# Biases added where PSUM is read, output projections joined with their layer norms, and 14 products ahead of each

## The chip, the cores and the metric

The kernel runs on one core of one Trainium2 chip. The metric is the device time of one execution in microseconds (us).

## The reference

A two-layer post-norm decoder over 2048 tokens of width 256, with 16 heads and a context of 1601 tokens. The change touches the projections and the output products of three of its four attentions: `l0a` (causal, rotary), `l0x` (context, top 64) and `l1a` (self, top 64).

```python
qkv = einsum('bsi,oi->bso', x, w_qkv) + b_qkv      # l0a; l0x and l1a: q @ W.T + b, and so on
q, k = rope(q, cos, sin), rope(k, cos, sin)        # l0a alone
...                                                # scores * 1/4, mask or top 64, softmax, @ v
out = einsum('bsi,oi->bso', o, w_out) + b_out
x = layernorm(x + out)                             # mean and variance over 256, eps 1e-5
```

## The kernel before

All stages run one after the other on one core, each in a block of its own that ends with a barrier of all engines. `project` turns three 256x256 weights on TensorE, then forms q and k transposed in four units (q or k, 128 features each) of up to four chunks of 512 tokens in four PSUM banks; each chunk is two fp32 products and a third one with a single row (bias times ones). With rope there are two such chains per chunk (plain and rotated weights), which VectorE joins with the cos and sin tables. Each unit is then split into three bf16 parts by ScalarE and VectorE in turn and stored. Last, V is formed tile by tile (128 tokens) in two banks that ScalarE empties after its last split. `finish_rows` divides by the softmax sums, turns the result, multiplies by the output weights (again with a bias product) and adds to the tokens; `layer_norm` then runs as a separate block and turns the normed tokens for the next stage. Semaphores set the order: a product waits for its bank, a take for its product.

Of the kernel before, what the change touches and what calls it, by code (L numbers as in the profile page):

```python
# [30 lines left out]
P = 128  # L31
D = 256
# [109 lines left out]
def project(nc, G, A, tag, srcT, nk, wq, wk, wv, bq, bk, bv, rope, mask, V):  # L142
# [3 lines left out]
    with ExitStack() as stack:  # L146
# [3 lines left out]
        bias = s.sb("bias", [1, 3, D])  # L150
        if rope:
# [11 lines left out]
        loaded, turned, w_ready = s.sem("loaded"), s.sem("turned"), s.sem("w_ready")  # L163
        formed, taken, v_formed, v_taken, split, rest_done, stored, masked, v_clear = (
            s.sem(x) for x in ("formed", "taken", "v_formed", "v_taken", "split", "rest_done",
                               "stored0", "masked", "v_clear"))
        stored = [stored, s.sem("stored1")]
        roped, r_chain = s.sem("roped"), s.sem("r_chain")
        n_loads = 6 + (16 if rope else 0) + (1 if mask is not None else 0)
# [3 lines left out]
        W_STEPS = 4 if rope else 1  # L173
        n_w = 3 + (2 * 2 if rope else 0) + (4 if rope else 0)
# [5 lines left out]
        @block.sync  # L180
        def _(sp):
            for i, (w, b) in enumerate(((wq, bq), (wk, bk), (wv, bv))):
                sp.dma_start(w_rows[:, i], w.rearrange("(c p) d -> p c d", p=P)).then_inc(loaded, 16)
                sp.dma_start(bias[:, i], b).then_inc(loaded, 16)
            if rope:
                for g in range(P // DH):
                    sp.dma_start(cos[g * DH:(g + 1) * DH], A["const_rope"][0]).then_inc(loaded, 16)
                    sp.dma_start(sin[g * DH:(g + 1) * DH], A["const_rope"][1]).then_inc(loaded, 16)
            if mask is not None:
                sp.dma_start(maskb[:, 0:nk], mask.bitcast(U8)).then_inc(loaded, 16)  # L190
# [15 lines left out]
        @block.tensor  # L206
        def _(pe):
            pe.wait_ge(loaded, n_loads * 16)
            for i in range(3):
                if i == 2:  # L210
                    pe.wait_ge(w_ready, W_STEPS)
                for ic in range(KC):
                    for oc in range(KC):
                        mm = nc.tensor.transpose(banks[i % 2][:, ic * D + oc * P:ic * D + (oc + 1) * P],
                                                 w_rows[:, i, oc, ic * P:(ic + 1) * P], G.ident[:])
                mm.then_inc(turned, 1)
            pe.wait_ge(w_ready, n_w)
            for n, (u, c) in enumerate(order):
                w, oc = units[u]
                a, m = chunks[u][c]  # L220
                if n >= 4 // per:
                    pe.wait_ge(taken, n - 4 // per + 1)
                for r in range(per):
                    bank = banks[(n * per + r) % 4]
                    wt, bt = (wT, bias) if r == 0 else (wR, biasR)
                    for ic in range(KC):
                        nc.tensor.matmul(bank[:, 0:m], wt[:, w, ic, oc * P:(oc + 1) * P],
                                         src[w][:, ic, a:a + m], start=(ic == 0), stop=False)
                    mm = nc.tensor.matmul(bank[:, 0:m], bt[:, w, oc * P:(oc + 1) * P], G.ones[0:1, 0:m],
                                          start=False, stop=True)  # L230
                mm.then_inc(formed, 1)
            for t, (a, m) in enumerate(kt):
                if t >= 2:
                    pe.wait_ge(v_taken, t - 1)
                for ic in range(KC):
                    nc.tensor.matmul(vbanks[t % 2][0:m, 0:D], srcT[:, ic, a:a + m], wT[:, 2, ic, :],
                                     start=(ic == 0), stop=False)
                nc.tensor.matmul(vbanks[t % 2][0:m, 0:D], G.ones[0:1, 0:m], bias[:, 2, :],
                                 start=False, stop=True).then_inc(v_formed, 1)

        @block.scalar
        def _(act):
            for i in range(3):
                act.wait_ge(turned, i + 1)
                bank = banks[i % 2][:].rearrange("p (c d) -> p c d", c=KC)
                nc.scalar.activation(wT[:, i], bank, ACT.Copy).then_inc(w_ready, 1)
                if rope and i < 2:
                    pair = bank.rearrange("p c (f two) -> p c f two", two=2)
                    out = wR[:, i].rearrange("p c (f two) -> p c f two", two=2)
                    nc.scalar.activation(out[:, :, :, 0], pair[:, :, :, 1], ACT.Copy, scale=-1.0).then_inc(w_ready, 1)  # L250
                    nc.scalar.activation(out[:, :, :, 1], pair[:, :, :, 0], ACT.Copy).then_inc(w_ready, 1)
                    if i == 0:
                        act.wait_ge(loaded, n_loads * 16)
# [3 lines left out]
                    nc.scalar.activation(bo[:, :, 1], bp[:, :, 0], ACT.Copy).then_inc(w_ready, 1)  # L257
            for u, (w, oc) in enumerate(units):
                n = S if w == 0 else nk
                if not rope:  # L260
                    if u >= 2:
                        act.wait_ge(rest_done, 2 * (u - 1))
                    for c, (a, m) in enumerate(chunks[u]):
                        at = (ends[u - 1] if u else 0) + c
                        act.wait_ge(formed, at + 1)
                        nc.scalar.activation(full[:, u % 2, a:a + m], banks[at % 4][:, 0:m], ACT.Copy,
                                             scale=0.25 if w == 0 else 1.0).then_inc(taken, 1)
# [10 lines left out]
            for t, (a, m) in enumerate(kt):  # L278
                act.wait_ge(v_formed, t + 1)
                nc.scalar.activation(V[0:m, t].rearrange("p (h d) -> p h d", h=H),  # L280
                                     vbanks[t % 2][0:m, 0:D].rearrange("p (h d) -> p h d", h=H),
                                     ACT.Copy).then_inc(v_taken, 1)

        @block.vector
        def _(dve):
            if rope:
                dve.wait_ge(loaded, n_loads * 16)
            for u, (w, oc) in enumerate(units):
                n = S if w == 0 else nk
                if rope:  # L290
                    scale = 0.25 if w == 0 else 1.0
                    for c, (a, m) in enumerate(chunks[u]):
                        at = (ends[u - 1] if u else 0) + c
                        dve.wait_ge(formed, at + 1)
                        if at:
                            dve.wait_ge(roped, at)
                        nc.vector.scalar_tensor_tensor(out=part[:, 0, 0:m], in0=banks[(2 * at) % 4][:, 0:m],
                                                       scalar=scale, in1=cos[:, a:a + m], op0=ALU.mult,
                                                       op1=ALU.mult).then_inc(r_chain, 1)
                        nc.vector.scalar_tensor_tensor(out=part[:, 1, 0:m], in0=banks[(2 * at + 1) % 4][:, 0:m],  # L300
                                                       scalar=scale, in1=sin[:, a:a + m], op0=ALU.mult,
                                                       op1=ALU.mult).then_inc(taken, 1)
# [6 lines left out]
                if rope:  # L309
                    dve.wait_ge(roped, ends[u])  # L310
                nc.vector.tensor_tensor(rest[:, 0:n], full[:, u % 2, 0:n], parts[:, u % 2, 0, 0:n],
                                        ALU.subtract).then_inc(rest_done, 1)
                dve.wait_ge(split, 3 * u + 2)
                nc.vector.tensor_tensor(rest[:, 0:n], rest[:, 0:n], parts[:, u % 2, 1, 0:n],
                                        ALU.subtract).then_inc(rest_done, 1)
            dve.wait_ge(v_clear, 1)
            if mask is not None:

                dve.wait_ge(loaded, n_loads * 16)
# [494 lines left out]
def finish_rows(nc, G, A, tag, wo, bo, O_all, den_eps=None):  # L814

    DV = DH + 1
    with ExitStack() as stack:
        s = Scope(nc, stack, tag)
        w_rows, wT = s.sb("w_rows", [P, KC, D]), s.sb("wT", [P, KC, D])
        bias = s.sb("bias", [1, D])  # L820
# [3 lines left out]
        turns = [s.ps(f"turn{b}", [P, CH]) for b in range(3)]  # L824
        banks = [s.ps(f"bank{b}", [P, CH]) for b in range(4)]
        loaded, w_turned, w_ready, inverted, normed, turned, taken, formed, added = (s.sem(x) for x in (
            "loaded", "w_turned", "w_ready", "inverted", "normed", "turned", "taken", "formed", "added"))
        block = stack.enter_context(nc.Block())
        G4 = QT // 4

# [4 lines left out]

        @block.tensor
        def _(pe):
            def weights():
                pe.wait_ge(loaded, 32)
                for ic in range(KC):  # L840
                    for oc in range(KC):
                        mm = nc.tensor.transpose(turns[2][:, ic * D + oc * P:ic * D + (oc + 1) * P],
# [13 lines left out]
            def out(t):  # L856
# [4 lines left out]
                for c in range(KC):  # L861
                    nc.tensor.matmul(bank, yT[:, t, c * P:(c + 1) * P], wT[:, c], start=(c == 0), stop=False)
                nc.tensor.matmul(bank, G.ones[0:1, 0:P], bias[:], start=False, stop=True).then_inc(formed, 1)

            turn(0)
            turn(1)
            weights()
            pe.wait_ge(w_ready, 1)
            for p in range(QT // 2):
                for t in range(2):  # L870
                    out(2 * p + t)
                if p + 2 < QT // 2:
                    turn(p + 2)

        @block.scalar
        def _(act):
# [4 lines left out]

            take(0)
            take(1)
            act.wait_ge(w_turned, 1)
            nc.scalar.activation(wT[:], turns[2][:].rearrange("p (c d) -> p c d", c=KC), ACT.Copy).then_inc(w_ready, 1)
            for p in range(2, QT // 2):
                take(p)

        @block.vector
        def _(dve):  # L890
            den = O_all[:, :, :, DH]
# [1525 lines left out]
```

## Time and profile before

| | value |
|---|---|
| time, median of 3 runs | 8955.28 us (8953.83 to 8968.33) |
| profiled execution | 8971.08 us, span 8969.3 us |
| granted TensorE clock, mean | 0.779 of full speed |
| TensorE busy | 6782.5 us (76%) |
| VectorE busy | 6449.7 us (72%) |
| ScalarE busy | 4457.7 us (50%) |
| GpSimd busy | 3925.8 us (44%) |

The busy shares are averages over stages of different limits. Granted clocks of stretches that the change touches:

| stretch, us from the start | what runs | TensorE busy, us | granted clock |
|---|---|---|---|
| 27 to 152 | `project` with rope, q and k | 100.48 | 0.86 |
| 152 to 176 | its last split, first V tiles | 14.44 | 0.65 |
| 855 to 911 | `finish_rows` of `l0a` | 49.52 | 0.54 |
| 911 to 950 | its end, layer norm, next loads | 21.77 | 0.54 |
| 3434 to 3526 | `finish_rows` and norm of `l0x` | 67.30 | 0.55 |
| 6878 to 6970 | `finish_rows` and norm of `l1a` | 67.02 | 0.55 |

A clock of 0.5 is 1.2 GHz, 1.0 is 2.4 GHz.

### The profile page before, as it was taken

The numbers are of one execution on the slowest core, as the hardware profiler recorded it, in microseconds if no ns is written. First come the engines' busy times: TensorE is split into PE (matmuls) and PEld (weight loads), VectorE is DVE, ScalarE is ACT, GpSimd is POOL, SyncE is SP. The second block draws the span as 40 slices with busy tenths as digits, with TensorE's granted clock in tenths as the row PEclk, the third lists the DMA queues.
The fourth block names the chain that finished last, engine by engine and source line by source line (L and its number), as shares of the span: only waits on it lengthen the run. The fifth ranks groups of instructions, "written<-read, shape, count | busy, mean of one in ns | idle before, by whom it ended". The sixth has DMA issues, their size and how long they took to land. (4 is left out here: it accounts for less than half of the span.)

```text
span 8969.3 us, 158459 instructions
## 1 busy us (share of the span) xinstructions
PE 6782.5 (76%) x31468; PEld 2754.4 (31%) x31468; DVE 6449.7 (72%) x41621; ACT 4457.7 (50%) x8515; POOL 3925.8 (44%) x2595
## 2 busy tenths in 40 slices
PE   7899667675577767999675777776747799999974
PEld 3333223222222224556222222322313322222213
DVE  2664399999999994555499999999996344444424
ACT  1465356664566653111376777776755423332320
POOL 0000145554455541222165666665644045655550
PEclk7899566666666665999677777776766899999996
DMA  2100100000000000000100000000000411111112
GB/s 59 29 21 9 35 5 8 5 8 5 5 8 8 5 5 2 28 21 7 39 5 5 9 9 6 9 6 9 6 5 2 161 32 42 30 42 34 30 41 65
DMA packets 81550, 192.91 MB, mean 22 GB/s; under 512 B 23728, under 2 KB 38062, under 8 KB 77230
## 3 DMA queue, kind: packets, MB, share of 16 engines
q1 hardware_dynamic: 72366, 169.98, 6.9%
q10 hardware_dynamic: 8192, 12.59, 0.6%
q14 instruction: 721, 5.91, 0.2%
q8 instruction: 271, 4.44, 0.2%
HBM read 118.97 MB, written 62.76 MB: 20 GB/s over the span
## 5 line engine op out<-in xcount | busy, mean ns | idle before, releaser
L2059 DVE TENSOR_REDUCE l1xc_part_max<-l1xc_by_query 128x1 f32<-128x512 f32 (+1 forms) x1024 | 560.4, 571 | 757.7 <-PE l1xc_by_query L1918 736.5
L2017 ACT ACTIVATE l1xc_prob<-l1xc_less_max 128x512 f32<-128x512 f32 (+1 forms) x832 | 451.4, 594 | 1007.5 <-PE l1xc_less_max L1932 934.3
L557 PE MATMUL l1ac_by_query<-l1ac_k_stack,l1ac_q_stack 97*128 (+1 forms) x1024 | 420.9, 468 | 692.6 <-ACT keep_xT L652 362.5
L745 DVE MAX8 l1ac_cand<-l1ac_score 128x8 f32<-128x39 f32 (+1 forms) x6656 | 863.8, 193 | 28.7 <-ACT l1ac_score L652 16.8
L557 PE MATMUL l0xc_by_query<-l0xc_k_stack,l0xc_q_stack 97*128 (+2 forms) x1024 | 376.9, 433 | 662.8 <-ACT keep_xT L652 450.3
L527 POOL TENSOR_SCALAR l1ac_lost<-l1ac_score,l1ac_tops 128x2048 bf16<-128x2048 f32 x128 | 695.7, 5435 | 410.8 <-DVE l1ac_tops L764 383.1
L745 DVE MAX8 l1ac_cand<-keep_xT 128x8 f32<-128x39 f32 (+1 forms) x6656 | 863.7, 192 | 4.4
L1880 POOL TENSOR_TENSOR l1xc_total<-l1xc_total,l1xc_prob 128x2048 f32<-128x2048 f32 (+1 forms) x176 | 793.9, 4511 | 71.5 <-POOL l1xc_v_tile L1890 71.2
L745 DVE MAX8 l0xc_cand<-l0xc_score 128x8 f32<-128x31 f32 (+1 forms) x6656 | 801.9, 183 | 28.0 <-ACT l0xc_score L652 15.7
L745 DVE MAX8 l0xc_cand<-keep_xT 128x8 f32<-128x31 f32 (+1 forms) x6656 | 802.3, 182 | 4.4
L527 POOL TENSOR_SCALAR l1ac_lost<-keep_xT,l1ac_tops 128x2048 bf16<-128x2048 f32 x128 | 696.0, 5438 | 242.7 <-DVE l1ac_tops L764 242.7
L527 POOL TENSOR_SCALAR l0xc_lost<-l0xc_score,l0xc_tops 128x1601 bf16<-128x1601 f32 x128 | 554.7, 4334 | 403.0 <-DVE l0xc_tops L764 223.2
L527 POOL TENSOR_SCALAR l0xc_lost<-keep_xT,l0xc_tops 128x1601 bf16<-128x1601 f32 x128 | 554.6, 4333 | 296.9 <-DVE l0xc_tops L764 296.9
L680 ACT ACTIVATE l1ac_prob<-l1ac_less_max 128x512 f32<-128x512 f32 x1024 | 582.2, 589 | 97.7 <-PE l1ac_less_max L573 89.7
L764 DVE MAX8 l1ac_tops<-l1ac_cand 128x8 f32<-128x52 f32 (+4 forms) x2048 | 598.6, 292 | 0.3
L764 DVE MAX8 l0xc_tops<-l0xc_cand 128x8 f32<-128x52 f32 (+4 forms) x2048 | 597.7, 292 | 0.3
L680 ACT ACTIVATE l0xc_prob<-l0xc_less_max 128x512 f32<-128x512 f32 (+1 forms) x832 | 476.6, 590 | 143.1 <-PE l0xc_less_max L573 142.6
L571 PE MATMUL l1ac_less_max<-l1ac_far,l1ac_lost 128*128 128x128 bf16 x4096 | 532.2, 270 | 7.7 <-POOL l1ac_lost L527 4.5
L573 PE MATMUL l1ac_less_max<-l1ac_q_stack,l1ac_k_stack 100*128 (+1 forms) x1024 | 527.0, 515 | 0.0
L571 PEld LDWEIGHTS l1ac_less_max<-l1ac_far,l1ac_lost 128*128 128x128 bf16 x4096 | 366.8, 122 | 491.4 <-issue 422.1
L1309 DVE TENSOR_REDUCE l0ac_part_max<-l0ac_by_query 128x1 f32<-128x512 f32 (+3 forms) x640 | 366.9, 608 | 196.3 <-PE l0ac_by_query L1173 86.1
L1932 PE MATMUL l1xc_less_max<-l1xc_q,l1xc_k 64*128 64x512 f32 (+1 forms) x1664 | 474.7, 647 | 0.0
(461 smaller groups left out, 14669.0 us busy)
## 6 DMA issues: line engine op xcount, KB each, us to landing
l1xc_k<-wide_k SPq DMA_DIRECT2D x32, 400.2 KB, 5.3
moe_w<-in_L_ffn_mlp_w_dram SPq DMA_DIRECT2D x16, 512.0 KB, 4.2
wide_q<-l1xp_full SPq DMA_DIRECT2D x8, 1024.0 KB, 3.9
wide_q_parts<-l1xp_parts SPq DMA_DIRECT2D x16, 512.0 KB, 5.5
l1xc_q_hm<-wide_q_parts SPq DMA_DIRECT2D x32, 256.0 KB, 3.7
l1xc_q<-wide_q SPq DMA_DIRECT2D x32, 256.0 KB, 6.2
wide_sums<-l1xc_o_out ACTq DMA_DIRECT2D x64, 128.0 KB, 2.3
l1xf_num<-wide_sums SPq DMA_DIRECT2D x16, 512.0 KB, 11.6
```

The source lines that it names most:

```text
L527: nc.gpsimd.tensor_scalar(lost[:, i % 8, 0:nk], score[i % 4][:, 0:nk], tops[:, i % 8, TOPK - 1:TOPK], None, ALU.is_lt).then_inc(masked, 1)
L557: nc.tensor.matmul(sA[c % 2][:, 0:w], Qm[0:SHIFT_ROW, bass.ds(at + i * P, P)], Kb[0:SHIFT_ROW, bass.ds(at + a, w)], start=True, stop=True) ...
L571: nc.tensor.matmul(bank[0:w, t * P:(t + 1) * P], lost[:, (4 * c + t) % 8, j * P:j * P + w], far[:], start=(t == 0), stop=False, skip_group ...
L573: nc.tensor.matmul(bank[0:w], Kb[:, bass.ds(at + j * P, w)], Qm[:, bass.ds(at + c * CH, CH)], start=False, stop=True, skip_group_check=Tru ...
L680: nc.scalar.activation(prob[0:w, k % 2, j % 4], yP[y_bank(c, j)][0:w], ACT.Exp).then_inc(y_taken, 1)
L745: seg = nc.vector.max(new[:, j:8 * NSEG:NSEG], score[i % 4][:, a:a + w])
L764: ins = nc.vector.max(some, part)
L1309: nc.vector.tensor_reduce(part_max[:, i % 2, c:c + 1], sA[k % 3][:, 0:seen_keys(i, c)], AX.X, ALU.max).then_inc(a_taken, 1)
L1880: nc.gpsimd.tensor_tensor(total[0:n], total[0:n], prob[0:n, buf(j)], ALU.add).then_inc(added_p, 1)
L1932: nc.tensor.matmul(yP[r][0:n], k32[half, key], q32[half, at], start=False, stop=True).then_inc(y_formed, 1)
L2017: nc.scalar.activation(prob[0:n, buf(j), c], yP[c % 2][0:n], ACT.Exp).then_inc(y_taken, 1)
L2059: nc.vector.tensor_reduce(part_max[:, i % 2, c:c + 1], a_bank(i, c)[:, 0:w], AX.X, ALU.max).then_inc(a_taken, 1)
```

## The change

In `project`, the bias products leave the chains. Eight (with rope) or four one-column products put the q and k biases into columns of one bank, which ScalarE copies to SBUF once; the reader of each bank adds them (ScalarE's take, or VectorE's two rope products, whose scale of 0.25 moves into the weights). V's bias is spread over the partitions once, and VectorE adds it as it takes V, two tiles of it between the two subtractions of the last unit. TensorE waits for the weight loads alone, VectorE for the tables.

```diff
-            pe.wait_ge(loaded, n_loads * 16)
+            pe.wait_ge(loaded, 6 * 16)
...
                     for ic in range(KC):
-                        nc.tensor.matmul(bank[:, 0:m], wt[:, w, ic, oc * P:(oc + 1) * P],
-                                         src[w][:, ic, a:a + m], start=(ic == 0), stop=False)
-                    mm = nc.tensor.matmul(bank[:, 0:m], bt[:, w, oc * P:(oc + 1) * P], G.ones[0:1, 0:m],
-                                          start=False, stop=True)
+                        mm = nc.tensor.matmul(bank[:, 0:m], wt[:, w, ic, oc * P:(oc + 1) * P],
+                                              src[w][:, ic, a:a + m], start=(ic == 0), stop=(ic == KC - 1))
                 mm.then_inc(formed, 1)
+            pe.wait_ge(cols_taken, 3)
...
-            for t, (a, m) in enumerate(kt):
-                act.wait_ge(v_formed, t + 1)
-                nc.scalar.activation(V[0:m, t].rearrange("p (h d) -> p h d", h=H),
-                                     vbanks[t % 2][0:m, 0:D].rearrange("p (h d) -> p h d", h=H),
-                                     ACT.Copy).then_inc(v_taken, 1)
...
+            def take_v(t):
+                m = kt[t][1]
+                dve.wait_ge(v_formed, t + 1)
+                nc.vector.tensor_tensor(V[0:m, t], vbanks[t % 2][0:m, 0:D], v_bias[0:m], ALU.add).then_inc(v_taken, 1)
...
                         nc.vector.scalar_tensor_tensor(out=part[:, 0, 0:m], in0=banks[(2 * at) % 4][:, 0:m],
-                                                       scalar=scale, in1=cos[:, a:a + m], op0=ALU.mult,
-                                                       op1=ALU.mult).then_inc(r_chain, 1)
+                                                       scalar=bias_cols[:, 0, w, oc:oc + 1], in1=cos[:, a:a + m],
+                                                       op0=ALU.add, op1=ALU.mult).then_inc(r_chain, 1)
...
+                if u == len(units) - 1:
+                    dve.wait_ge(cols_taken, 3)
+                    for t in range(2):
+                        take_v(t)
                 dve.wait_ge(split, 3 * u + 2)
...
+            for t in range(2, len(kt)):
+                take_v(t)
             dve.wait_ge(v_clear, 1)
```

In `finish_rows`, GpSimd adds the spread bias to the tokens, and the layer norm's work goes into the same block, group by group of four tiles. TensorE begins with 14 bf16 products of the identity with 512 columns of zeros, into a bank that is overwritten later.

```diff
+        @block.gpsimd
+        def _(pool):
+            pool.wait_ge(spread_set, 1)
+            for t in range(QT):
+                nc.gpsimd.tensor_tensor(G.x_tok[:, t], G.x_tok[:, t], spread[:], ALU.add).then_inc(biased, 1)
...
                 for c in range(KC):
-                    nc.tensor.matmul(bank, yT[:, t, c * P:(c + 1) * P], wT[:, c], start=(c == 0), stop=False)
-                nc.tensor.matmul(bank, G.ones[0:1, 0:P], bias[:], start=False, stop=True).then_inc(formed, 1)
...
+                    mm = nc.tensor.matmul(bank, yT[:, t, c * P:(c + 1) * P], wT[:, c], start=(c == 0), stop=(c == KC - 1))
+                mm.then_inc(formed, 1)
...
+            for _ in range(IDLE):
+                nc.tensor.matmul(banks[3][:], G.identb[:], G.zerob[:], start=True, stop=True)
+            weights()
             turn(0)
             turn(1)
-            weights()
             pe.wait_ge(w_ready, 1)
-            for p in range(QT // 2):
+            for p in range(PAIRS):
                 for t in range(2):
                     out(2 * p + t)
-                if p + 2 < QT // 2:
+                if p + 2 < PAIRS:
                     turn(p + 2)
+                if p % 2 and p >= 3:
+                    turn_back(p // 2 - 1)
+            turn_back(G4 - 1)
...
             for t in range(QT):
+                dve.wait_ge(biased, t + 1)
                 dve.wait_ge(formed, t + 1)
                 nc.vector.tensor_tensor(G.x_tok[:, t], banks[t % 4][:, 0:D], G.x_tok[:, t], ALU.add).then_inc(added, 1)
-    layer_norm(nc, G, A, tag + "n")
+                if t % 4 == 1 and t >= 4:
+                    scale(t // 4 - 1)
+                dve.wait_ge(added, t + 1)
+                nc.vector.bn_stats(bn[:, t], G.x_tok[:, t]).then_inc(stats, 1)
+                if t % 4 == 3:
+                    for k in range(t - 3, t + 1):
+                        dve.wait_ge(stats, k + 1)
+                        nc.vector.bn_aggr(mv[:, k], bn[:, k]).then_inc(agg, 1)
+            scale(G4 - 1)
```

`scale(g)` on VectorE takes the reciprocal of the root and norms four tiles; `turn_back(g)` on TensorE turns those four tiles for the next stage, and ScalarE copies them out.

## Rows read from the trace of the kernel before

**Rows 1.** Timeline of `project` with rope: start us, us, engine, line, operation [idle before]
```profile
49.83 1.97 PE L214 MATMUL l0ap_bank<-keep_ident,l0ap_w_rows 128*128 128x128 f32 x8 [23.46 <-DMA l0ap_sin<-in_const_rope_dram]
...
131.86 0.69 DVE L305 TENSOR_TENSOR l0ap_full<-l0ap_part 128x512 f32<-128x512 f32 x1
132.27 1.12 PE L229 MATMUL l0ap_bank<-keep_ones,l0ap_bias 1*128 1x512 f32 x2
132.58 1.91 ACT L273 ACTIVATE l0ap_parts<-l0ap_full 128x2048 bf16<-128x2048 f32 x1 [13.39 <-DVE l0ap_full L305]
```

**Rows 2.** Timeline of the V tiles in `l1a`'s projection
```profile
4356.07 2.07 PE L236 MATMUL l1ap_vbank<-l1ap_wT,keep_xT 128*128 128x256 f32 x4 [9.34 <-ACT l1a_v L280]
4358.07 1.22 PE L238 MATMUL l1ap_vbank<-l1ap_bias,keep_ones 1*128 1x256 f32 x2
```

**Rows 3.** Timeline of `l0a`'s finish and layer norm, first and last issue
```profile
860.22 0.43 SPq L833 DMA_DIRECT2D l0af_w_rows<-in_L_attn_w_out_dram  x1
...
940.47 0.40 SPq L183 DMA_DIRECT2D l0xp_w_rows<-in_L_xattn_wq_w_dram  x1
```

More of the change, by code:

```diff
@@ L150, in project @@
         bias = s.sb("bias", [1, 3, D])
+        bias_cols = s.sb("bias_cols", [P, 2, 2, KC])
+        v_bias = s.sb("v_bias", [P, D])
         if rope:
@@ L162, in project @@
         vbanks = [s.ps(f"vbank{b}", [P, CH]) for b in range(2)]
[L163 to L167, printed above, removed]
+        cols_bank = s.ps("cols_bank", [P, CH])
+        loaded, r_loaded, m_loaded, turned, w_ready = (s.sem(x) for x in (
+            "loaded", "r_loaded", "m_loaded", "turned", "w_ready"))
+        formed, taken, v_formed, v_taken, split, rest_done, masked, v_clear, cols_formed, cols_taken = (
+            s.sem(x) for x in ("formed", "taken", "v_formed", "v_taken", "split", "rest_done", "masked", "v_clear",
+                               "cols_formed", "cols_taken"))
+        stored = [s.sem("stored0"), s.sem("stored1")]
         roped, r_chain = s.sem("roped"), s.sem("r_chain")
-        n_loads = 6 + (16 if rope else 0) + (1 if mask is not None else 0)
         units = [(w, oc) for w in range(2) for oc in range(KC)]
@@ L172, in project @@
         src = [G.xT, srcT]
-        W_STEPS = 4 if rope else 1
-        n_w = 3 + (2 * 2 if rope else 0) + (4 if rope else 0)
+        SCALE = (0.25, 1.0)
+        W_STEPS = 5 if rope else 1
+        n_w = 1 + 2 * W_STEPS
         per = 2 if rope else 1
@@ L186, in _ @@
                 for g in range(P // DH):
-                    sp.dma_start(cos[g * DH:(g + 1) * DH], A["const_rope"][0]).then_inc(loaded, 16)
-                    sp.dma_start(sin[g * DH:(g + 1) * DH], A["const_rope"][1]).then_inc(loaded, 16)
+                    sp.dma_start(cos[g * DH:(g + 1) * DH], A["const_rope"][0]).then_inc(r_loaded, 16)
+                    sp.dma_start(sin[g * DH:(g + 1) * DH], A["const_rope"][1]).then_inc(r_loaded, 16)
             if mask is not None:
-                sp.dma_start(maskb[:, 0:nk], mask.bitcast(U8)).then_inc(loaded, 16)
+                sp.dma_start(maskb[:, 0:nk], mask.bitcast(U8)).then_inc(m_loaded, 16)
             for u, (w, oc) in enumerate(units):
@@ L216, in _ @@
                 mm.then_inc(turned, 1)
+            nc.tensor.matmul(vbanks[0][:, 0:D], G.ones[0:1, 0:P], bias[:, 2, :], start=True, stop=True)
+            if rope:
+                pe.wait_ge(w_ready, 2 * W_STEPS)
+            for r in range(per):
+                for w in range(2):
+                    for oc in range(KC):
+                        row = (bias, biasR)[r] if rope else bias
+                        mm = nc.tensor.matmul(cols_bank[:, (r * 2 + w) * KC + oc:(r * 2 + w) * KC + oc + 1],
+                                              row[:, w, oc * P:(oc + 1) * P], G.ones[0:1, 0:1], start=True, stop=True)
+            mm.then_inc(cols_formed, 1)
             pe.wait_ge(w_ready, n_w)
@@ L235, in _ @@
                 for ic in range(KC):
[L236 to L239, printed above, removed]
+                    mm = nc.tensor.matmul(vbanks[t % 2][0:m, 0:D], srcT[:, ic, a:a + m], wT[:, 2, ic, :],
+                                          start=(ic == 0), stop=(ic == KC - 1))
+                mm.then_inc(v_formed, 1)
         @block.scalar
@@ L245, in _ @@
                 bank = banks[i % 2][:].rearrange("p (c d) -> p c d", c=KC)
-                nc.scalar.activation(wT[:, i], bank, ACT.Copy).then_inc(w_ready, 1)
+                by = SCALE[i] if rope and i < 2 else 1.0
+                nc.scalar.activation(wT[:, i], bank, ACT.Copy, scale=by).then_inc(w_ready, 1)
                 if rope and i < 2:
@@ L257, in _ @@
                     nc.scalar.activation(bo[:, :, 1], bp[:, :, 0], ACT.Copy).then_inc(w_ready, 1)
+            act.wait_ge(cols_formed, 1)
+            for w in range(2):
+                at = cols_bank[:, 0:4 * KC].rearrange("p (r w c) -> p r w c", r=2, w=2)
+                nc.scalar.activation(bias_cols[:, 0:per, w], at[:, 0:per, w], ACT.Copy, scale=SCALE[w]).then_inc(cols_taken, 1)
+            act.wait_ge(cols_taken, 2)
+            nc.scalar.activation(v_bias[:], vbanks[0][:, 0:D], ACT.Copy).then_inc(cols_taken, 1)
             for u, (w, oc) in enumerate(units):
@@ L265, in _ @@
                         act.wait_ge(formed, at + 1)
-                        nc.scalar.activation(full[:, u % 2, a:a + m], banks[at % 4][:, 0:m], ACT.Copy,
-                                             scale=0.25 if w == 0 else 1.0).then_inc(taken, 1)
+                        nc.scalar.activation(full[:, u % 2, a:a + m], banks[at % 4][:, 0:m], ACT.Identity,
+                                             scale=SCALE[w], bias=bias_cols[:, 0, w, oc:oc + 1]).then_inc(taken, 1)
                     act.wait_ge(taken, ends[u])
@@ L297, in _ @@
                         nc.vector.scalar_tensor_tensor(out=part[:, 0, 0:m], in0=banks[(2 * at) % 4][:, 0:m],
[L298 to L299 removed]
+                                                       scalar=bias_cols[:, 0, w, oc:oc + 1], in1=cos[:, a:a + m],
+                                                       op0=ALU.add, op1=ALU.mult).then_inc(r_chain, 1)
                         nc.vector.scalar_tensor_tensor(out=part[:, 1, 0:m], in0=banks[(2 * at + 1) % 4][:, 0:m],
[L301 to L302 removed]
+                                                       scalar=bias_cols[:, 1, w, oc:oc + 1], in1=sin[:, a:a + m],
+                                                       op0=ALU.add, op1=ALU.mult).then_inc(taken, 1)
                         dve.wait_ge(r_chain, at + 1)
@@ L819, in finish_rows @@
         w_rows, wT = s.sb("w_rows", [P, KC, D]), s.sb("wT", [P, KC, D])
-        bias = s.sb("bias", [1, D])
+        bias, spread = s.sb("bias", [1, D]), s.sb("spread", [P, D])
         inv = s.sb("inv", [P, QT, H])
@@ L823, in finish_rows @@
         yT = s.sb("yT", [P, QT, D])
-        turns = [s.ps(f"turn{b}", [P, CH]) for b in range(3)]
+        bn, mv = s.sb("bn", [P, QT, 6]), s.sb("mv", [P, QT, 2])
+        dev, eps = s.sb("dev", [P, QT]), s.sb("eps", [P, 1])
+        turns = [s.ps(f"turn{b}", [P, CH]) for b in range(2)]
         banks = [s.ps(f"bank{b}", [P, CH]) for b in range(4)]
-        loaded, w_turned, w_ready, inverted, normed, turned, taken, formed, added = (s.sem(x) for x in (
-            "loaded", "w_turned", "w_ready", "inverted", "normed", "turned", "taken", "formed", "added"))
+        back = [s.ps(f"back{c}", [P, CH]) for c in range(KC)]
+        (loaded, w_turned, w_ready, spread_formed, spread_set, biased, inverted, normed, turned, taken, formed, added,
+         stats, agg, rooted, dev_set, scaled, back_turned, back_taken) = (s.sem(x) for x in (
+             "loaded", "w_turned", "w_ready", "spread_formed", "spread_set", "biased", "inverted", "normed", "turned",
+             "taken", "formed", "added", "stats", "agg", "rooted", "dev_set", "scaled", "back_turned", "back_taken"))
         block = stack.enter_context(nc.Block())
         G4 = QT // 4
+        PAIRS = QT // 2
+        IDLE = 14
         @block.sync
@@ L839, in weights @@
                 pe.wait_ge(loaded, 32)
+                nc.tensor.matmul(back[0][:, 0:D], G.ones[0:1, 0:P], bias[:], start=True, stop=True).then_inc(spread_formed, 1)
                 for ic in range(KC):
                     for oc in range(KC):
-                        mm = nc.tensor.transpose(turns[2][:, ic * D + oc * P:ic * D + (oc + 1) * P],
+                        mm = nc.tensor.transpose(back[1][:, ic * D + oc * P:ic * D + (oc + 1) * P],
                                                  w_rows[:, oc, ic * P:(ic + 1) * P], G.ident[:])
@@ L861, in out, with turn_back @@
                 for c in range(KC):
-                    nc.tensor.matmul(bank, yT[:, t, c * P:(c + 1) * P], wT[:, c], start=(c == 0), stop=False)
-                nc.tensor.matmul(bank, G.ones[0:1, 0:P], bias[:], start=False, stop=True).then_inc(formed, 1)
+                    mm = nc.tensor.matmul(bank, yT[:, t, c * P:(c + 1) * P], wT[:, c], start=(c == 0), stop=(c == KC - 1))
+                mm.then_inc(formed, 1)
+            def turn_back(g):
+                pe.wait_ge(scaled, 4 * (g + 1))
+                if g:
+                    pe.wait_ge(back_taken, KC * g)
+                else:
+                    pe.wait_ge(spread_set, 1)
+                    pe.wait_ge(w_ready, 1)
+                for c in range(KC):
+                    for k in range(4):
+                        mm = nc.tensor.transpose(back[c][:, k * P:(k + 1) * P],
+                                                 G.x_tok[:, 4 * g + k, c * P:(c + 1) * P], G.ident[:])
+                    mm.then_inc(back_turned, 1)
+            for _ in range(IDLE):
+                nc.tensor.matmul(banks[3][:], G.identb[:], G.zerob[:], start=True, stop=True)
+            weights()
             turn(0)
             turn(1)
-            weights()
             pe.wait_ge(w_ready, 1)
-            for p in range(QT // 2):
+            for p in range(PAIRS):
                 for t in range(2):
                     out(2 * p + t)
-                if p + 2 < QT // 2:
+                if p + 2 < PAIRS:
                     turn(p + 2)
+                if p % 2 and p >= 3:
+                    turn_back(p // 2 - 1)
+            turn_back(G4 - 1)
         @block.scalar
@@ L880, in take, with root, take_back, scale @@
                                      ACT.Copy).then_inc(taken, 1)
+            def root(g):
+                act.wait_ge(agg, 4 * (g + 1) + 1)
+                nc.scalar.activation(dev[:, 4 * g:4 * g + 4], mv[:, 4 * g:4 * g + 4, 1], ACT.Sqrt,
+                                     bias=eps[:]).then_inc(rooted, 1)
+            def take_back(g):
+                for c in range(KC):
+                    act.wait_ge(back_turned, KC * g + c + 1)
+                    nc.scalar.activation(G.xT[:, c, 4 * g * P:4 * (g + 1) * P], back[c][:], ACT.Copy).then_inc(back_taken, 1)
+            act.wait_ge(spread_formed, 1)
+            nc.scalar.activation(spread[:], back[0][:, 0:D], ACT.Copy).then_inc(spread_set, 1)
+            act.wait_ge(w_turned, 1)
+            nc.scalar.activation(wT[:], back[1][:].rearrange("p (c d) -> p c d", c=KC), ACT.Copy).then_inc(w_ready, 1)
             take(0)
             take(1)
[L884 to L887, printed above, removed]
+            for p in range(PAIRS):
+                if p + 2 < PAIRS:
+                    take(p + 2)
+                if p % 2:
+                    root(p // 2)
+                    if p >= 3:
+                        take_back(p // 2 - 1)
+            take_back(G4 - 1)
         @block.vector
         def _(dve):
+            def scale(g):
+                dve.wait_ge(rooted, g + 1)
+                nc.vector.reciprocal(dev[:, 4 * g:4 * g + 4], dev[:, 4 * g:4 * g + 4]).then_inc(dev_set, 1)
+                dve.wait_ge(dev_set, g + 1)
+                for t in range(4 * g, 4 * g + 4):
+                    nc.vector.tensor_scalar(G.x_tok[:, t], G.x_tok[:, t], mv[:, t, 0:1], dev[:, t:t + 1],
+                                            ALU.subtract, ALU.mult).then_inc(scaled, 1)
+            nc.vector.memset(eps[:], EPS).then_inc(agg, 1)
             den = O_all[:, :, :, DH]
```

14 lines of the change are left out of this document (7 added, 7 removed).

## The prediction

> Where the change acts, TensorE sets the pace nearly everywhere, often at the lower clock.
>
> Projection with rope: TensorE first works at 49.83 us, held by the sin table [rows 1]. Now it needs only the weights, and two chunks should wait in PSUM when the tables land. That brings VectorE's first rope product forward by about 15 us. The 32 bias pairs of about 1.05 us [rows 1] also go, but only half of that shows: each unit then runs into VectorE, four ropes of 2 us plus the alternating split of 8.6 us, so it lasts some 20 us instead of 23.8. Together about 36 us. In the other two projections ScalarE already sets the units; only the first unit gains, 5 us each. All q and k work: 45 us.
>
> V tiles: each costs 3.15 us at 1.2 GHz, of which the bias is 1.15 [rows 2]. Without it a tile takes 2.0 us, and two more are hidden in the last split. Over the three projections 58 us, and about 25 more if the denser products raise the clock.
>
> Finish and norm: one takes 80.3 us [rows 3]. Without bias products, a block boundary and the separate norm, but with about 2.7 us of delay from the idle products and the turns in between, I estimate 61 us at 1.2 GHz. If the clock rises to 2.4 GHz, VectorE and TensorE both need about 1.4 us a tile and the stage takes 40 us. Three of them: 57 to 120 us. A clock that rises in most finishes gives about 100.
>
> Sum: 45 + 60 + 100, about 205 us, so 8750 us. If no stage gains its clock the time is near 8800; if all do, near 8710.
>
> The strongest way to the slower side is that TensorE, now idle 4 us in each unit, falls to 1.2 GHz, and GpSimd's token additions hold VectorE up, and shifted clocks in the attentions add the rest: about 8980 us.
>
> I predict 8750 us, range 8700 to 8805; faster 0.97, within 0.2% 0.015, slower 0.015.

## The result and the profile after

The changed kernel takes 8695.28 us (median of 4 runs, 8686.93 to 8704.01) against 8954.56 us of the kernel before: a ratio of 0.9713, 95% interval 0.97 to 0.9726. It is 259 us faster. The forecast was 8750 us with a range of 8700 to 8805, so the direction is right and the gain was put 54 us too low, which leaves the time 5 us below the range. Stage times and clocks below are each read from one profiled execution of a kernel.

First the head of the page of the changed kernel: span, busy time of the engines, granted TensorE clock in 40 slices.

```profile
span 8693.6 us, 157925 instructions
...
PE 6502.8 (75%) x31114; PEld 2666.4 (31%) x31240; DVE 6476.1 (74%) x41675; ACT 4444.7 (51%) x8491; POOL 3965.1 (46%) x2643
...
PEclk7999666665666667999677777776767999999986
```

TensorE lost 280 us of busy time (6782.5 before), though only 354 of 31,468 matmul records went. In the six stages that changed its busy time fell from 544.1 to 281.0 us. The one-row bias products alone had 185.6 us of the 544.1; the rest is the same work at a higher clock, less what the new products cost. VectorE and GpSimd work a little longer than before. The slices are too coarse to show a stage of 80 us in a span of 8700, so the stages are measured apart, each from its first DMA issue to the next stage's first issue or product:

| stage | before, us | after, us | difference |
|---|---|---|---|
| projection `l0a` (rope) | 206.7 | 144.7 | -62.0 |
| projection `l0x` | 121.3 | 88.5 | -32.8 |
| projection `l1a` | 135.5 | 95.1 | -40.4 |
| finish and norm `l0a` | 80.3 | 35.9 | -44.4 |
| finish and norm `l0x` | 79.7 | 33.3 | -46.4 |
| finish and norm `l1a` | 79.7 | 35.3 | -44.4 |
| all else | 8266.1 | 8260.8 | -5.3 |

The six stages give 270 us. The profiled execution of before (8971 us) was 16 us above that kernel's median, so the two spans differ by more than the medians do.

The timeline of the projection with rope answers to [rows 1]: start, duration, engine, line, operation, idle time before.

```profile
35.02 1.97 PE L218 MATMUL l0ap_bank<-keep_ident,l0ap_w_rows 128*128 128x128 f32 x8 [8.11 <-DMA l0ap_bias<-in_L_attn_b_qkv_dram]
...
49.63 0.75 DVE L316 SCALAR_TENSOR_TENSOR l0ap_part<-l0ap_bank,l0ap_bias_cols,l0ap_cos 128x512 f32<-128x512 f32 x1 [34.23 <-PE l0ap_bank L241]
...
62.06 1.91 ACT L292 ACTIVATE l0ap_parts<-l0ap_full 128x2048 bf16<-128x2048 f32 x1 [18.16 <-DVE l0ap_full L324]
...
71.94 3.78 PE L241 MATMUL l0ap_bank<-keep_xT,l0ap_wT 128*128 128x512 f32 x4 [5.29 <-DVE l0ap_part L319]
...
83.25 1.91 ACT L292 ACTIVATE l0ap_parts<-l0ap_full 128x2048 bf16<-128x2048 f32 x1 [10.74 <-DVE l0ap_full L324]
```

TensorE starts at 35.02 us instead of 49.83; the load that now ends last is that of the biases. The first split starts at 62.06 us and the next at 83.25, so this unit takes 21.2 us (the two others take 20.8 and 22.4). In between TensorE stands 5.29 us, and its next group of four products takes 3.78 us: that is 1.2 GHz, where the same group takes 1.88 us at 2.4 GHz.

The V tiles of `l1a` answer to [rows 2]; the same view.

```profile
4162.64 10.63 PE L249 MATMUL l1ap_vbank<-l1ap_wT,keep_xT 128*128 128x256 f32 x48 [0.72 <-DVE l1a_v L303]
4163.80 0.42 DVE L303 TENSOR_TENSOR l1a_v<-l1ap_vbank,l1ap_v_bias 128x256 f32<-128x256 f32 x1 [0.89 <-PE l1ap_vbank L249]
```

The next takes follow at 4164.67 and 4165.53 us. A tile is taken every 0.86 us, where one took 3.15 us before. From the start of its last split to the next stage, `l1a` needed 61.4 us before and 27.3 us now.

The finish and norm stages answer to [rows 3]. The view is the busy time by stretch: stretch, length, then busy time of TensorE, its weight loads, VectorE, ScalarE, GpSimd, then the granted clock, DMA share, GB/s.

```profile
801.00:836.90 35.90, 29.15 (x147) 22.10 (x148) 28.01 (x75) 11.97 (x23) 11.15 (x16) 0.88 0.03 8
3299.90:3333.20 33.30, 26.76 (x147) 21.44 (x148) 27.96 (x74) 11.96 (x23) 13.08 (x16) 0.93 0.03 9
6655.60:6690.90 35.30, 28.45 (x147) 21.85 (x148) 27.94 (x74) 11.97 (x23) 11.47 (x16) 0.90 0.03 8
```

The first of them in the kernel before, same view:

```profile
860.20:940.50 80.30, 64.71 (x164) 38.94 (x164) 25.47 (x72) 11.74 (x19) 0.03 (x1) 0.52 0.01 4
```

All three ran at 0.52 to 0.53, the lower level, with 64.7 us of TensorE. Now TensorE has 27 to 29 us and VectorE 28 us: VectorE sets the pace as much as TensorE does.

### The profile page after: what moved, and what is told of

Read it like the earlier page. It is cut to its first block and busy times, and to the rows that moved or that the text cites. A ratio compares the mean times of both kernels' runs of the same rounds, so it can differ in the third digit from the quotient of the medians.

```text
span 8693.6 us, 157925 instructions
## 1 busy us (share of the span) xinstructions
PE 6502.8 (75%) x31114; PEld 2666.4 (31%) x31240; DVE 6476.1 (74%) x41675; ACT 4444.7 (51%) x8491; POOL 3965.1 (46%) x2643
```

## The experiments

In all six stages the clock was higher than before. The forecast had treated that as a matter of chance, so the runs ask what raised it: the idle products, the missing one-row products, or something else in the change.

### The idle products taken out (`no_idle`)

```diff
-        IDLE = 14
+        IDLE = 0
```

> The changed kernel without the 14 idle products at the start of the three finishes; everything else as changed. With them a finish stage (first weight load of the finish to the first load of the next stage) takes 33.3 to 35.9 us and its output products run at 2.4 GHz. Theory A, the idle products raise the clock and nothing else in the finish would: each stage stays at 1.2 GHz and takes about 60 us, the kernel about 8770 us. Theory B, the clock was held down by the one-row bias products, and the finish without them rises by itself after some 10 to 15 us as the first chunks of the projections do: each stage takes 38 to 42 us and the kernel 8700 to 8715 us, so the idle products are worth little.

Measured: 8742.1 us, ratio to before 0.9751 (0.9726 to 0.9777). The finish stages:

```profile
795.60:831.50 35.90, 26.57 (x134) 22.03 (x134) 29.14 (x75) 12.19 (x23) 13.07 (x16) 0.83 0.03 8
3292.20:3328.50 36.30, 25.86 (x134) 21.70 (x134) 28.09 (x74) 12.19 (x23) 11.62 (x16) 0.85 0.03 8
6654.90:6690.10 35.20, 26.12 (x134) 21.87 (x134) 28.48 (x74) 12.19 (x23) 12.80 (x16) 0.85 0.03 8
```

They sum to 107.4 us against 104.5 with the idle products. Theory A falls: in the joined finish the 14 products are worth 3 us in all. Yet the kernel is 47 us slower (34 us by the two ratios, as the kernel before was slower beside this one too). That lies in the wide attention (the fourth, in the second layer over the context), which nothing touched: 1603.5 us from its first product to the next stage, against 1555.7. The waits of TensorE in it (who waited for what: us in total, times, longest), without the idle products:

```profile
PE l1xc_less_max L2025 <- issue: 19.9, 6, 3.8
PE l1xc_less_max L2021 <- issue: 10.8, 6, 1.9
```

and in the changed kernel:

```profile
PE l1xc_less_max L2021 <- issue: 12.6, 6, 2.2
```

Six times, once per loop turn, TensorE stands for some 3 us more (19.9 us in all, the longest 3.8) and waits for nothing that the trace shows. The rest of the 48 us is TensorE's busy time, 1485.2 us instead of 1455.6 for the same products: the granted clock of the stage is 0.95 instead of 0.97.

### One-row products put back in the V and output tiles (`one_row_back`)

```diff
-                    mm = nc.tensor.matmul(vbanks[t % 2][0:m, 0:D], srcT[:, ic, a:a + m], wT[:, 2, ic, :],
-                                          start=(ic == 0), stop=(ic == KC - 1))
-                mm.then_inc(v_formed, 1)
+                    nc.tensor.matmul(vbanks[t % 2][0:m, 0:D], srcT[:, ic, a:a + m], wT[:, 2, ic, :],
+                                     start=(ic == 0), stop=False)
+                nc.tensor.matmul(vbanks[t % 2][0:m, 0:D], G.ones[0:1, 0:m], bias[:, 2, :], start=False, stop=True).then_inc(v_formed, 1)
```

The same is done in `out` of the finish, and the biases added later are scaled by zero.

> The changed kernel with a one-row bias product put back behind the two products of each V tile (three projections) and of each output tile (three finishes); the biases added where PSUM is read are set to zero there, the 14 idle products stay. Theory B, one-row products of this size hold the clock down: the V tails (33 tiles after the last split) run at 1.2 GHz and 3.15 us a tile instead of 0.86, 70 us more, and the finishes lose the clock again after the idle products, 20 to 30 us more each: kernel 8820 to 8860 us. Rival C, the clock rises for another reason (order of the work, shorter idle before the tail, idle products) and one-row products only cost their own time: 0.6 to 0.8 us for each of about 90 tiles where TensorE sets the pace, kernel about 8740 to 8755 us, and the granted clock in these stages as in the changed kernel.

Measured: 8869.2 us, ratio to before 0.9896 (0.9871 to 0.9921). The V tail of `l0a`, timeline:

```profile
147.79 1.22 PE L252 MATMUL l0ap_vbank<-l0ap_bias,keep_ones 1*128 1x256 f32 x2
148.94 2.08 PE L250 MATMUL l0ap_vbank<-l0ap_wT,keep_xT 128*128 128x256 f32 x4
```

The next pair starts at 152.09 us: a tile every 3.15 us, as in [rows 2], to the end of the tail. The projections take 170.9, 110.5 and 123.3 us, 76 us more in all than in the changed kernel. That is theory B. But the finishes (44.0, 45.2, 44.8 us) don't lose their clock: it is 0.97, 0.97 and 0.93, and a tile takes 1.69 us. That half of the expectation was wrong. The first of them, stretch view:

```profile
824.80:868.80 44.00, 39.48 (x179) 24.53 (x180) 26.90 (x75) 12.22 (x24) 11.77 (x16) 0.97 0.03 7
```

### The same products with 128 rows (`full_row`)

```diff
-                nc.tensor.matmul(vbanks[t % 2][0:m, 0:D], G.ones[0:1, 0:m], bias[:, 2, :], start=False, stop=True).then_inc(v_formed, 1)
+                nc.tensor.matmul(vbanks[t % 2][0:m, 0:D], G.ones[:, 0:m], v_full[:], start=False, stop=True).then_inc(v_formed, 1)
```

`v_full` is the spread bias over 128; `out` gets the same.

> As the run before (a third product behind the two of each V and output tile), but the third product has 128 rows (ones times the spread bias over 128) instead of one row, the same columns and number of instructions. Theory B in its form that the rows count: the clock rises as in the changed kernel, the products cost their own time only, 0.5 us a tile at 2.4 GHz, kernel about 8730 to 8745 us. Rival D, any third product of the same columns keeps TensorE at 1.2 GHz here: same stage times as with the one-row product. Under rival C both kernels are equal at about 8745 us.

Measured: 8791.4 us, ratio to before 0.9805 (0.978 to 0.983). The V tail of `l0a` again, timeline:

```profile
134.89 1.06 PE L252 MATMUL l0ap_vbank<-l0ap_v_full,keep_ones 128*128 128x256 f32 x2
135.74 1.47 PE L250 MATMUL l0ap_vbank<-l0ap_wT,keep_xT 128*128 128x256 f32 x4
...
137.05 0.59 PE L252 MATMUL l0ap_vbank<-l0ap_v_full,keep_ones 128*128 128x256 f32 x2
```

The clock rises at about 136 us. The three projections take 148.2, 93.4 and 100.6 us, only 14 us more in all than the changed kernel. With one-row products they took 170.9, 110.5 and 123.3. So rival D falls, and rival C with it: the same columns and the same number of instructions cost 76 us with one row and 14 us with 128. The finishes (39.0, 39.5, 38.9 us at 0.94 to 0.95) pay no more than the products' own time, 12.9 us in all.

Both kernels are some 68 us dearer than their six stages explain (174 us over the changed kernel with 106 in the stages for one row, 96 with 27 for 128 rows). The attention of `l1a` took 2545.4 and 2542.8 us instead of 2466.0, the wide attention 16 us less in both, and with 128 rows that of `l0a` 11 us more. Its full searches, from the instructions that write `l1ac_top_full`, in the changed kernel and then with one-row products (count, ns, first and last start):

```profile
L815 DVE MAX8 l1ac_top_full<-l1ac_score x32: 2294/2295/2296, 4539.4 to 6429.4; 128x8 f32<-128x2048 f32 x32
```

```profile
L817 DVE MAX8 l1ac_top_full<-l1ac_score x40: 2295/2295/2296, 4635.6 to 6604.3; 128x8 f32<-128x2048 f32 x40
L817 DVE MAX8 l1ac_top_full<-keep_xT x8: 2295/2295/2296, 5755.6 to 5788.6; 128x8 f32<-128x2048 f32 x8
```

48 instead of 32 is two tiles more that fail the quick search, each with 8 of these and 7 replacements of 2.28 us, about 34 us. The branch depends on the data, and the biases are added in another order, so a different rounding would explain the two tiles; no run shows that it does.

### The idle products alone in the kernel before (`before_idle`)

```diff
+            for _ in range(14):
+                nc.tensor.matmul(banks[3][:], G.identb[:], G.zerob[:], start=True, stop=True)
             turn(0)
             turn(1)
             weights()
```

> The kernel before with the 14 idle products alone, at the start of its three finishes; bias products and the separate layer norm as before. Theory A, idle products alone raise the clock and it stays: output tiles take 1.7 us instead of 3.15, each finish about 22 us shorter, kernel about 8890 us. Theory B: with one-row products in each tile the clock does not stay up, each finish is at most 5 us shorter or 2 to 3 us longer by the late start, kernel 8940 to 8965 us.

Measured: 8871.2 us, ratio to before 0.9899 (0.9873 to 0.9925). The finish stages:

```profile
857.70:912.80 55.10, 42.13 (x177) 25.73 (x178) 25.46 (x72) 11.21 (x19) 0.01 (x1) 0.85 0.02 6
...
6815.10:6867.70 52.60, 40.17 (x177) 25.46 (x178) 25.09 (x71) 11.31 (x19) 0.00 (x0) 0.87 0.02 6
```

The middle one takes 52.7 us. Here they are worth 79 us in three stages. Once up, the clock stays up with one-row products in every tile. So theory B is half right: these products don't bring the clock down; in the kernel before it never came up among them.

### Neither part in the joined finish (`one_row_no_idle`)

The one-row products of `one_row_back`, with `IDLE = 0`.

> The changed kernel with one-row bias products back in the V and output tiles (the biases added where PSUM is read are zero there) and without the 14 idle products. It completes the square of the finish stage: idle products without one-row products 33.3 to 35.9 us, neither 35.2 to 36.3 us, both 44.0 to 45.2 us. Theory E, either of the two parts is enough to have the clock up and only their joint absence keeps it down: each finish stays at a granted clock of 0.5 to 0.6 and takes 62 to 70 us. Rival F, the joined order of the finish (norm work and turns between the output products) would raise the clock anyway: about 48 us at a clock over 0.8. The V tails stay at 1.2 GHz as with the idle products. The attention of l1a runs two more full searches with this rounding, 77 us, as in the two kernels with a third product. Kernel 8920 to 8960 us under E, plus up to 50 us if its wide attention stalls; about 8875 under F.

Measured: 8872.3 us, ratio to before 0.9919 (0.9897 to 0.9941).

```profile
824.00:872.30 48.30, 41.74 (x166) 26.73 (x166) 27.44 (x75) 12.51 (x24) 12.89 (x16) 0.82 0.02 6
3358.20:3403.60 45.40, 38.64 (x166) 25.34 (x166) 27.04 (x74) 12.62 (x24) 12.44 (x16) 0.89 0.02 6
6836.60:6881.40 44.80, 38.28 (x166) 25.13 (x166) 27.05 (x74) 12.62 (x24) 12.34 (x16) 0.89 0.02 7
```

Theory E, which I held, falls: the clock rises without the idle products and with the one-row ones. Something else differs from the kernel before. The first finish up to the rise, at about 839.7 us (timeline of TensorE), shows two candidates.

```profile
827.92 1.12 PE L884 MATMUL l0af_back<-keep_ident,l0af_w_rows 128*128 128x128 f32 x4
828.82 1.91 PE L894 MATMUL l0af_turn<-keep_ident,l0af_y 128*128 128x128 f32 x8
830.66 2.05 PE L904 MATMUL l0af_bank<-l0af_wT,l0af_yT 128*128 128x256 f32 x4
...
839.70 1.08 PE L905 MATMUL l0af_bank<-l0af_bias,keep_ones 1*128 1x256 f32 x2
840.71 1.13 PE L904 MATMUL l0af_bank<-l0af_wT,l0af_yT 128*128 128x256 f32 x4
```

The weights are turned first, and the turns of the tiles run into the first output product with no gap. In the kernel before the tiles came first, and TensorE stood 0.69 us for the weights' copy:

```profile
867.28 2.07 PE L862 MATMUL l0af_bank<-l0af_wT,l0af_yT 128*128 128x256 f32 x4 [0.69 <-ACT l0af_wT L885]
```

The other candidate is the joining with the norm. The dense start isn't all of it, though: here the rise comes 7 us after it, behind two tiles with one-row products at 1.2 GHz.

### The idle products moved (`idle_moved`)

```diff
-        IDLE = 14
+        IDLE = 0
...
+            for _ in range(14):
+                nc.tensor.matmul(banks[3][:], G.identb[:], G.zerob[:], start=True, stop=True)
             pe.wait_ge(loaded, 6 * 16)
```

> The changed kernel with the 14 idle products moved from the start of each finish to the start of each projection, where TensorE waits for the weights, so the program holds as many TensorE instructions ahead of the wide attention as the changed kernel. Without any idle products the kernel took 8742 us, but its three finishes took as long; 47 us of the difference lay in the wide attention, where TensorE stood 3 to 4 us with no visible wait once in each of six loop turns more than in the changed kernel. Theory G, that stall depends on where the loop's code lies: here the finishes again take 35 to 36 us, the extra stalls are gone, the wide attention (first product to the next stage) takes 1540 to 1560 us instead of 1604, and the kernel 8680 to 8700 us. Rival H, the 47 us are a run state or come from the clock's phase after the finish: the wide attention takes about 1604 us again, kernel about 8735 to 8745.

Measured: 8674.7 us, ratio to before 0.9693 (0.9673 to 0.9714). The finishes take 34.7, 35.1 and 35.2 us, the wide attention 1543.1 us. Its waits of TensorE have lost the extra stall:

```profile
PE l1xc_less_max L2023 <- issue: 12.1, 6, 2.2
```

Rival H falls: the extra stall goes when the 42 products stand elsewhere ahead of the loop, so here they do their good as filler. Whether their number or the place of the loop's code decides is not shown, and something else acts on this stage too: it took 1557.9 us in the kernel before and 1569.2 us with the same instructions in another order (below).

### The new starting order in the kernel before (`before_order`)

```diff
+            weights()
             turn(0)
             turn(1)
-            weights()
```

ScalarE's copies follow the same order.

> The kernel before with one change in its three finishes: TensorE turns the weights first and then the first two pairs of tiles (ScalarE takes them in that order), as in the joined finish, so that TensorE doesn't stand for 0.7 us between its turns and its first output product. Theory I, that start without a gap raises the clock and the one-row products behind it don't lower it again: the three finishes with their norms take 52 to 58 us instead of 80 at a granted clock over 0.75, the kernel 8870 to 8890 us. Rival J, the joining itself (norm work, turns back and GpSimd's additions in the same block) raises it: the stages stay at 78 to 80 us and 0.52, kernel about 8950 us.

Measured: 8881.4 us, ratio to before 0.994 (0.9918 to 0.9963).

```profile
860.50:916.30 55.80, 40.12 (x164) 26.32 (x164) 25.47 (x72) 11.74 (x19) 0.02 (x1) 0.80 0.02 6
3407.50:3464.70 57.20, 42.93 (x164) 27.44 (x164) 25.08 (x71) 11.74 (x19) 0.00 (x0) 0.79 0.02 5
6824.60:6881.50 56.90, 42.77 (x164) 27.44 (x164) 25.09 (x71) 11.74 (x19) 0.00 (x0) 0.78 0.02 5
```

The same instructions in another order: 169.9 us instead of 239.7. The clock rose in all three, but at the end of the dense start in the first only. In the two others it rose 7 us later, in the third like this:

```profile
6837.25 1.91 PE L862 MATMUL l1af_bank<-l1af_wT,l1af_yT 128*128 128x256 f32 x4
6839.10 0.89 PE L863 MATMUL l1af_bank<-l1af_bias,keep_ones 1*128 1x256 f32 x2
```

In the kernel before, the same four turns and four output products stand six times in each finish, without a pause and without a rise. So the order decides whether the clock comes up, but the trace doesn't show by which stretch.

### The old starting order in the joined finish (`joined_old_order`)

The kernel of `one_row_no_idle` with `turn(0)`, `turn(1)` ahead of `weights()`, and ScalarE's copies likewise.

> The joined finish with one-row products and without idle products (stages of 44.8 to 48.3 us, clock 0.82 to 0.89), with the order of the kernel before at its start: the first pairs of tiles first, then the spread bias and the weights, so that TensorE stands before its first output product. Theory I: the clock stays down, each finish takes 65 to 72 us at a clock under 0.6, kernel 8930 to 8950 us. Rival J: the finishes stay at 45 to 50 us and the kernel at about 8872 us.

Measured: 8918.7 us, ratio to before 0.9978 (0.9959 to 0.9996). The finishes take 60.7, 60.7 and 56.2 us at a clock of 0.65 to 0.72, between the two expectations. TensorE's timelines of the first and the third show when it rises:

```profile
860.22 1.11 PE L894 MATMUL l0af_turn<-keep_ident,l0af_y 128*128 128x128 f32 x4
861.12 1.91 PE L916 MATMUL l0af_back<-keep_ident,keep_x_tok 128*128 128x128 f32 x8
862.83 1.44 PE L904 MATMUL l0af_bank<-l0af_wT,l0af_yT 128*128 128x256 f32 x4
...
6892.45 1.91 PE L904 MATMUL l1af_bank<-l1af_wT,l1af_yT 128*128 128x256 f32 x4
6894.29 1.03 PE L905 MATMUL l1af_bank<-l1af_bias,keep_ones 1*128 1x256 f32 x2
```

In the first two the clock stays down for 30 us and rises where a turn back stands between the turns and the next output products, the first longer run of full-row work without a one-row product in it. In the third it rises after 23 us, before any turn back. So theory I holds in that the old order keeps the clock down for long, but the joined finish comes up even so, which the kernel before never did in its 55 us. How much of that is the turn back and how much chance is open. This order also puts the one-row product that spreads the bias between the first turns and the weights, so it isn't the old start exactly.

## Why the prediction was right in kind and too small

The kernel became 259 us faster. The six stages that the change touches (three projections, three finishes with their norms) took 270 us less: 135 in the finishes, 90 in the V tiles, 45 in the q and k work, against 100, 60 and 45 in the forecast. The main cause is that TensorE, which set the pace there, lost its one-row bias products (185.6 of 544.1 us of its busy time there) and ran much of the rest at 2.4 instead of 1.2 GHz. With the one-row products put back in the V and output tiles alone, the six stages took 106 us more.

**The clock of the finish stages** was the step that failed. The forecast had three of them at 57 us of gain if TensorE stayed at 1.2 GHz, 120 if it rose in all, and took 100 "for most". It rose in all three, and the gain was 135 us (239.7 us of stages before, 104.5 after). The price of a risen stage was off too: 40 us forecast, 33.3 to 35.9 measured. About half of the 135 us is the clock, and what raised it wasn't what the change seemed to offer. In the old finish, turning the weights first and then the tiles, so that TensorE ran into its first output product without a stop of 0.69 us, was enough: with that order alone the three stages took 169.9 us instead of 239.7, at a granted clock of 0.79 instead of 0.52. By which stretch of products the clock rises stays open, for in two of the three it came 7 us behind that start. The diff showed this reordering, and the forecast has no term for it. The 14 idle products alone did the same in the old finish (160.4 us). In the new one they are superfluous: without them the three stages took 107.4 us. In this order of steps the rest came from joining the norm (169.9 to 138.5 us) and from dropping the one-row products (138.5 to 107.4 us). These are not independent shares: two parts of the change can each raise the clock, and the second adds almost nothing.

**The V tiles** were put at 60 us; they gave 90. The forecast counted 58 us at 1.2 GHz and only 2 of the 25 that it gave to a rising clock. In all three projections it rose during the tail. Here the one-row bias products were the cause: with them put back the tiles ran at 1.2 GHz and 3.15 us each to the end, and the projections took 76 us more. Third products of the same columns with 128 rows cost only 14 us, and the clock rose. A tile was also mis-sized. The forecast took 2.0 us at 1.2 GHz, from the start of a tile's products to that of its bias product. Without the bias product the takes came every 1.70 us, and every 0.86 us at 2.4 GHz.

**The q and k chains** were put at 45 us, and 45.1 us it was (30.5, 8.3 and 6.3 us up to the start of each projection's last split). That the sum fits is luck. The forecast had 36 us for the projection with rope and 5 for each of the others. Its own terms there, an earlier start of 15 us and four units of 20 instead of 23.8 us, add up to 30 and not 36, and they were nearly right: the first rope product came 15.4 us earlier, and the three full units took 20.8 to 22.4 us. The slip of 6 us stood in for the 4.6 us that were missing in the two others. The 20 us don't follow from the terms given for them either, four ropes of 2 us and a split of 8.6: VectorE also waits for TensorE between its ropes (2.59 and 1.23 us in one unit). Part of that is the mechanism that the forecast had named on the slower side: TensorE stands 5.29 us in each unit, and then its first four products take up to 3.78 us instead of 1.88. The first eight took 1.65, 2.04 and 3.22 us more than at 2.4 GHz in units of 20.84, 21.19 and 22.35 us, so nearly all of it shows in the unit.

**GpSimd's additions of the bias** to the tokens, feared to hold VectorE up, did little. They run 11 to 13 us beside the first tiles. VectorE's norm of the first group of four tiles, which falls beside them, took 2.71 to 3.21 us instead of 1.38 later: under 2 us a stage.

**The stages that nothing touched** weren't in the sum at all, and should have widened the range. Without the idle products the wide attention (the fourth, in the second layer over the context) took 1603.5 us instead of 1555.7, because TensorE stood some 3 us more once in each of six loop turns (19.9 us) and its products took 29.6 us longer at a lower clock. With the 14 products moved to the start of each projection it took 1543.1 us, and that kernel had the lowest time of all, 8674.7 us (its ratio, 0.9693, has an interval that overlaps the changed kernel's). The Trainium skill's page "Runtime: NRT & Kernel Launch", section "Instruction fetch mechanics", says that a taken branch whose target isn't in the two pages held forces a fetch before execution can go on. That would explain a stall that depends on the amount of code ahead. The traces agree as far as they go: the stall comes once in each turn and vanishes when as many instructions are added elsewhere ahead. They don't show the fetch itself, so the cause of the stall stays open.

The idle products were put at 2.7 us of delay in a finish. In `l0x` they took 2.97 us and cost next to nothing, as TensorE has to wait about as long for the weights; in `l0a` and `l1a` they took 5.36 and 4.65 us, at the lower clock for the most part, and delayed the start by 2 to 3 us, which the earlier rise of the clock gave back.

## What to carry to other kernels

When a stage keeps TensorE busy and still shows a granted clock near 0.5, look at its start and its one-row products before its work: here the order of the first twelve products, which left or closed a gap of 0.7 us, decided between 1.2 GHz for all of the next 55 us and 2.4 GHz within 14 us. Move biases out of one-row products where tiles are small; a full-row product of the same columns cost half as much (0.43 instead of 0.83 us at 2.4 GHz), and the clock rose beside it. When two parts of a change can each raise the clock, time each alone and both out; and when a small edit moves an untouched loop by tens of us, compare the loop's waits on nothing visible, and its data-dependent branches, before explaining the edit.

## What the runs showed of the hardware

- TensorE stayed at 1.2 GHz through 55 us of back-to-back work, in all three finishes of the kernel before: full-row products of 256 columns with a one-row product after each pair. The Trainium skill's page "TensorE: Matmul & The Clock Gate", section "The HAM clock gate", has it that "the default state is throttled, and activity releases the throttle". The traces agree on the two levels, but here work without a pause was not enough, and the measurement decides. Two other kernels had these one-row products and no idle ones, but turned the weights first and ran from the turns into the first output product without a gap or a one-row product. There the clock rose in all six finishes: in three at the end of that run, in three 7 us later. Which stretch raises it, and whether the gap or the place of the one-row products counts more, was not separated.
- One-row products don't hold the clock down everywhere. The q and k chains of the kernel before had one behind each pair of full-row products too, of 512 columns, and there the clock rose after 9 us:

```profile
58.16 2.07 PE L229 MATMUL l0ap_bank<-keep_ones,l0ap_bias 1*128 1x512 f32 x2
...
63.83 1.12 PE L229 MATMUL l0ap_bank<-keep_ones,l0ap_biasR 1*128 1x512 f32 x2
```

  In the V tiles of 256 columns it stayed down to the end (3.15 us a tile).
- The state lasts. The same output tiles with one-row products ran at 1.2 GHz for a whole finish (3.15 us a tile) or, behind 14 idle products, at 2.4 GHz for a whole finish (1.69 us a tile).
- A one-row product costs more than its share. At 2.4 GHz a tile of 256 columns takes 0.86 us without a third product, 1.29 with one of 128 rows and 1.69 with one of one row, the columns being equal (the first two in V tiles, the last in output tiles).
